# Shifting the attention steps of a fused four-layer kernel by one slot in its last stage

## The edit

One table entry per step is new. The steps gate, quads, gate2, v, sim, off, atd, av, w and x3 of the attention (sequence a) are issued one slot earlier; zT, x3T, lg, y and z stay. The steps accT, out, y4 and outb of the tail (sequence t) are issued one slot later. Within a slot nothing changes its order, but steps of a and t meet others than before: y4 now stands in the slot of sim and ahead of it (slot 5), where it stood in the slot of v (slot 4), and outb is issued in slot 7, ahead of av.

```diff
-AT = dict(zT=0, accT=1, out=3, gate=2, y4=4, quads=3, gate2=3, v=4, outb=6, sim=6, off=7, atd=7, av=8, w=9, x3=10, x3T=11, lg=12, y=7, z=11)
+AT = dict(zT=0, accT=2, out=4, gate=1, y4=5, quads=2, gate2=2, v=3, outb=7, sim=5, off=6, atd=6, av=7, w=8, x3=9, x3T=11, lg=12, y=7, z=11)
```

## The program it belongs to

```python
x = L0_attn_x                                    # (8, 512, 128)
x = _layernorm(x + _L0_attn_ref(x, ...))         # linear attention, 8 heads, two inner norms, MLP
x = _layernorm(x + _L0_ffn_ref(x, ...))          # 64 experts, top 8, capacity 64, plus a shared expert
x = _layernorm(x + _L1_attn_ref(x, ...))         # gated attention in groups of 32
x = _layernorm(x + _L1_ffn_ref(x, ...))          # 8 experts of width 256, top 2, all computed

def _L1_attn_ref(x, ...):
    normed = (x - mu) * rsqrt(var + LN_EPS) * ln_w + ln_b
    v, gate = split(silu(normed @ Wh + bh))
    qk = silu(normed @ Wqk + bqk)
    quad_q, lin_q, quad_k, lin_k = [(qk[..., None, :] * qk_w + qk_b)[..., h, :] for h in range(4)]
    sim = einsum('bgid,bgjd->bgij', quad_q, quad_k) / g + t5_rel_bias(rel_table)
    attn = where(causal_mask, 0.0, square(relu(sim)))
    quad_out = einsum('bgij,bgje->bgie', attn, vg)
    lin_out = lin_q @ (sum over earlier groups of lin_k^T v / g)
    return (gate * (quad_out + lin_out)) @ Wout + bout + x

def _L1_ffn_ref(x, Wg, W1, b1, Wo, bo):
    comb = top-2 softmax weights of x @ Wg.T     # (.., 8)
    for e in range(8):
        a, b = split(x @ W1[e].T + b1[e])
        out += ((a * sigmoid(b)) @ Wo.T + bo) * comb[..., e:e+1]
```

## Baseline

| | before |
|---|---|
| time, median of 3 | 850.65 us |
| the profiled execution | 850.09 us, span 848.2 us |
| granted TensorE clock, mean of the span | 0.799 |
| busy: PE / DVE / POOL / ACT | 642.3 / 480.6 / 443.7 / 259.9 us |
| first of the x3 transposes (L812), by pass | 443.6, 488.4, 536.8, 585.2, 636.2, 684.6, 737.0, 785.4 us |
| clock of the stretch 580 to 585 / 585 to 595 / 595 to 650 us | 1.00 / 0.66 / 1.00 |
| clock of the stretch 685 to 690 / 690 to 695 us | 0.56 / 0.50 |
| six expert matmuls of one slot, at clock 1.00 | 1.4 us |

### Its profile

How to read it: one execution, slowest core, us unless ns; L and a number is a source line. 1 busy time by engine, 2 the same in 40 slices (tenths; PEclk the granted TensorE clock), 3 DMA queues, 4 the chain that set the end, 5 groups by cost and what they waited for, 6 DMA issues and landing times.

```text
span 848.2 us, 10274 instructions
## 1 busy us (share of the span) xinstructions
PE 642.3 (76%) x3144; PEld 497.8 (59%) x3144; DVE 480.6 (57%) x1668; ACT 259.9 (31%) x519; POOL 443.7 (52%) x442
## 2 busy tenths in 40 slices
PE   2677777876392518992769899898989989898982
PEld 2565556654241406872547777677767777677752
DVE  0246776676897103444335567665666757566562
ACT  2222222221151102221515253352525335252330
POOL 5414323233367773448543667666586746733561
PEclk9966677777586555555587999998999979999995
DMA  6927322301291220004400203012030300000000
GB/s 156 325 108 310 143 104 78 136 31 31 76 246 24 80 74 22 32 29 153 154 1 1 100 1 112 1 37 76 0 111 0 111 1 9 5 0 14 1 12 13
DMA packets 46909, 61.80 MB, mean 73 GB/s; under 512 B 12851, under 2 KB 39572, under 8 KB 45844
## 3 DMA queue, kind: packets, MB, share of 16 engines
q1 hardware_dynamic: 44308, 56.08, 20.8%
q0 software_dynamic: 2560, 5.23, 2.1%
HBM read 35.10 MB, written 24.13 MB: 70 GB/s over the span
## 4 chain that ended last, share of the span: by engine, by line
PE 49%; DVE 23%; ACT 9%; issue 9%; POOL 5%; DMA 2%; another core or an unknown queue 2%; SPq 1%; POOLq 0%; DVEq 0%; ACTq 0%
PE pair L971 4%; PE pair L698 3%; DVE c_g L567 3%; PE pair L700 3%; PE pair L699 3%; POOL c_acc L346 3%; PE bank L981 2%; DVE cand L1419 2%; DVE keyT L1421 2%; PE bank L806 2%; DVE xw L1374 2%; PE bank L698 2%; ACT c_sg L438 2%; PE bank L793 2%
## 5 line engine op out<-in xcount | busy, mean ns | idle before, releaser
L346 POOL TENSOR_TENSOR c_acc<-c_acc,c_g 128x1024 f32<-128x1024 f32 x56 | 133.1, 2377 | 88.9 <-DVE c_g L567 88.2
L567 DVE SCALAR_TENSOR_TENSOR c_g<-pair,c_comb,c_sg 128x256 f32<-128x256 f32 x224 | 96.5, 475 | 67.0 <-ACT c_sg L438 66.1
L438 ACT ACTIVATE c_sg<-pair 128x512 f32<-128x512 f32 x128 | 76.2, 595 | 154.8 <-PE pair L700 151.1
L698 PE MATMUL pair<-c_w_hi,c_x3h 128*128 128x512 f32 x256 | 113.8, 445 | 5.5 <-DVE c_g L567 5.3
L700 PE MATMUL pair<-c_w_hi,c_x3l 128*128 128x512 f32 x256 | 104.8, 410 | 0.0
L699 PE MATMUL pair<-c_w_lo,c_x3h 128*128 128x512 f32 x256 | 104.8, 409 | 0.0
L698 PEld LDWEIGHTS pair<-c_w_hi,c_x3h 128*128 128x128 f32 x256 | 51.0, 199 | 22.4 <-DVE c_g L567 14.2
L700 PEld LDWEIGHTS pair<-c_w_hi,c_x3l 128*128 128x128 f32 x256 | 50.5, 197 | 12.3
L699 PEld LDWEIGHTS pair<-c_w_lo,c_x3h 128*128 128x128 f32 x256 | 50.9, 199 | 8.1
L1114 POOL DMA_INDIRECT routed_rows<-x1T_all,dest_row x32 | 31.4, 982 | 41.5 <-DVE x1T_all L961 39.1
L1442 DVE TENSOR_TENSOR hexp<-sil,pair 96x128 f32<-96x128 f32 x32 | 9.1, 283 | 69.8 <-ACT sil L953 57.5
(11 more groups left out here) (380 smaller groups left out, 1628.0 us busy)
## 6 DMA issues: line engine op xcount, KB each, us to landing
routed_rows<-rows_all SPq DMA_DIRECT2D x8, 2048.0 KB
c_c<-routed_rows SPq DMA_DIRECT2D x8, 2048.0 KB, 7.8
token_rows<-xw SPq DMA_DIRECT2D x8, 384.0 KB, 2.6
x<-in_L_attn_x SPq DMA_DIRECT2D x8, 256.0 KB, 2.9
base_all<-xw SPq DMA_DIRECT2D x8, 256.0 KB, 3.1
out<-c_outb SPq DMA_DIRECT2D x8, 256.0 KB, 5.1
wgu_late<-in_L_ffn_w_gate SPq DMA_DIRECT2D x4, 480.0 KB, 7.8
wgu_late<-in_L_ffn_w_up SPq DMA_DIRECT2D x4, 480.0 KB, 8.3
```

The costliest lines, as they stand in the source:

```text
L346: g.tensor_tensor(acc, acc, b[f"g{e % 2}"][:, :, :], ALU.add).then_inc(s["acc"], 1)
L438: a_.activation(b[f"sg{q % 2}"][:, :, :], self.pair[q % 2][:, :, H1:2 * H1], SIG).then_inc(s["sig"], 1)
L567: ins = v.scalar_tensor_tensor(out=dst[:, j, :], in0=self.pair[q % 2][:, x, 0:H1], scalar=b[f"comb{uf}"][:, j * E1 + e:j * E1 + e + 1], in ...
L698: t.matmul(dst, w_hi, x_hi, start=start, stop=False)
```

## Timing with the edit

Run time went up by 1.4%.

The changed kernel takes 862.95 us (median of 10 runs, 854.04 to 863.92) where the kernel before takes 850.02 us in the same rounds: a ratio of 1.014, with a 95% interval of 1.0108 to 1.0172. The profiled execution took 859.88 us, its span is 858.1 us, 9.9 us over that of before.

The account below looks back on a forecast made before the run. TensorE was taken as busiest in the last stage, with small gaps. Five passes losing 2.0 us each, one gaining about 1.7 us, made net +8 us; less about 1 us at pass starts, 857.5 us, range 845 to 865.

Parts of the forecast that it names:

- The collision on VectorE: Slots 5 to 7: tail statistics end 4.5 us later, right before the bias addition; TensorE waits 1.7 us at slots 6 and 7.
- The term of the full passes: Five passes with both a tail and a next sequence: rs_a and the transposes 2.0 us later each, 10 us lost.
- that of the pass with no tail: The one pass with experts and attention but no tail: gains about 1.7 us.
- the start of the passes: Start of passes, where the other sequence's transposes move to slot 2: about 1 us taken off the total.
- The GpSimd step: GpSimd waits for the tail's variance, 4.5 us later; its 2.62 us spare is used up, rs_a about 2.0 us late.
- The last attention pass: The attention pass without a next sequence: stays even.
- The way to the other side: Tail statistics only 2.5 us later, covered by GpSimd's 2.62 us spare before rs_a; six passes win about 1.4 us each, 842 us.

## Review

### Why the prediction was right, and what it missed

**The main cause.** The tail's residual and statistics, 3.4 us of VectorE, moved into the slot of the attention's similarity products and ahead of their bias addition. With this one step put back to slot 4 and all else of the change kept, the kernel took 836.48 us, against 862.95 us with the change and about 851 us before. The full pass fell from 50.4 to 48.1 us, where it was 48.4 us before. Most of that, 1.6 of 2.3 us, was won where TensorE had waited for the bias addition. A second cause is an order that the change turned round by itself: the statistics of y came behind the products of av. It cost 1.1 us in a full pass and 2.2 us in the first pass, and it stays with the tail's step put back.

**The direction and the range held.** Forecast were 857.5 us within 845 to 865, slower with a chance of 0.6; the change measured 862.95 us, a ratio of 1.014.

**The collision on VectorE held, with its size.** This step said that the tail's statistics would end 4.5 us later and the bias addition would start right behind. Counted from the pass's z transposes they end at 21.4 us where they ended at 16.8 us, 4.6 us later, and the bias addition follows within 0.2 us. TensorE was to wait 1.7 us at slot 6 and 1.7 us at slot 7; it waits 1.46 and 1.30 us (0.63 before, at slot 8). The projection, forecast at about the same time, starts 0.6 us later, 32.0 us into the pass instead of 31.4. The Trainium skill, page PSUM — Partial Sum Buffer, section Engine vs sequencer instructions, says that the queues of ScalarE, VectorE and GpSimd are strict FIFO. The trace agrees: in the pass shown the matmuls that the bias addition reads start by 617.8 us, but it starts at 621.21 us, behind statistics that it does not need.

**The term of the full passes held, that of the pass with no tail only by the clock.** Five full passes were to lose 2.0 us each; they lost 1.98 to 2.06 us where the clock fell in neither trace or for as long in both. The sum took off another 1 us for the start of the passes: the waits there did fall by 1.1 us (7.7 us against 4.0 and 2.6), but that is already inside the 2.0 us a pass. The pass with no tail was to gain 1.7 us and gained 1.31 us in the two traces. Compared at the same granted clock (0.87, with the kernel in which only the tail was moved, 43.80 against 43.49 us) it gained 0.3 us: the projection starts 1.4 us earlier in it, and the way from there to the transposes is 1.1 us longer (8.07 against 6.95 us). So the nearness of 1.31 to 1.7 is luck.

**The GpSimd step was right in size and only half right in cause.** rs_a, GpSimd's inverse deviation of the normed output, was to come 2.0 us later because GpSimd waits for the tail's variance. It starts 37.5 us into the pass, against 35.6 us before, 1.9 us later. But the variance is one of two holds. With GpSimd taking the variance only after the sum of the next sequence, the way from the projection to the transposes was still 8.06 us (8.28 with the change, 6.95 before): of the 1.3 us, only 0.2 came back. With the statistics of y also put ahead of the products of av it was 6.95 us and the kernel took 843.19 us. What the prediction missed is that the statistics of y stayed in slot 7 (the entry y=7) while av moved from slot 8 to slot 7. VectorE takes the products of av first within a slot, so the statistics of y, from which GpSimd's norm chain starts, went behind them. With either hold alone rs_a would have been late, so the 2.0 us came out although their stated cause carries little of them by itself.

**What that missed order did elsewhere.** The first attention pass has no experts and no tail, so the collision can't touch it. It was not in the sum, and its transposes came 1.76 us later in the trace, with a wait of 7.1 us where it had been 4.9 us. With the statistics of y put ahead this wait is 4.9 us again. The last attention pass was forecast even and lost about 0.6 us. The stretch after it is 1.75 us shorter, which was not in the sum either; about 0.6 us of that is schedule and the rest clock (mean 0.87 against 0.82 before).

**The size of the whole fell short.** The forecast was +7 us; the medians differ by 12.9 us, the two profiled executions by 9.9 us. At equal clock the schedule gives an estimated 12.0 us: 10.1 from the full passes, 2.2 from the first and 0.6 from the last attention pass, less 0.3 in the pass with no tail and 0.6 at the end. What the forecast lacked is thus mainly the 2.2 us of the first pass, 1.4 us that the pass with no tail did not gain, and the 1 us taken off for the starts of passes. One profile of each kernel can't say how the clock moved the medians.

**The way to the other side that the prediction named was not taken, and no run shows it.** It was that the tail's statistics come only 2.5 us later, GpSimd's spare covers them, and six passes win 1.4 us each, 842 us. The statistics came 4.6 us later. Putting the tail's step back one slot made them 1.7 us later than before and gave 836.48 us, but its full passes are only 0.3 us shorter than before, not 1.4, as the statistics of y still stand behind the products of av; about half of its gain between the profiled executions is falls of the clock (1.6 us against 6.6).

**Both halves of the shift lose.** With only the tail one slot later the kernel took 857.63 us, with only the attention one slot earlier 858.41 us. In both the tail's work sits in the slot right before the similarity products, and TensorE waits 0.85 us for the bias addition and 2.5 us for the sum for av in each full pass. The slots' distance is not the reason: with the whole change and only the tail's residual and statistics put back, these too sit right before the similarity products, and the first wait is gone and the second 0.9 us. There the tail's output matmuls stand behind the value matmuls and the tail's last norm (1.36 us of VectorE) behind the sum, and the tail's statistics end 18.5 us into the pass instead of 20.0 us as with the attention alone. These two orders were read from the traces and not tried one at a time.

### What to carry to other kernels

In a hand-placed pipeline, moving a group of steps by one slot also changes the order of steps that did not move, on every engine that takes its program in order. Before such a move, list for each engine which steps now share a slot and which stands first, and put a long step of one stream (here 3.4 us) where the other stream is waiting for a different engine. A wait on a second engine may be held twice; removing one hold showed 0.2 us here, and removing both 1.3 us in each full pass. And a time can move by as much as the schedule does through the clock alone, so compare equal passes at equal clock before putting a difference down to the schedule.

### What the runs showed of the hardware that was not expected

Where and how long the granted clock fell moved the time by amounts of the size of the schedule's. In the changed kernel, the clock over three stretches: the end of a full pass, from its normed output's transposes to the next z transposes, and two such ends with a fall (the columns are the stretch, its us, PE busy and instructions, clock, DMA share, GB/s):

```profile
640.17:650.38 10.21, 9.63 (x46) 1.00 0.00 0
690.58:704.73 14.15, 14.02 (x46) 0.64 0.00 0
744.97:758.21 13.24, 12.78 (x46) 0.74 0.00 1
```

The same 46 matmuls take 10.2 us at 2.4 GHz and 14.15 and 13.24 us where the clock stood at 1.2 GHz for part of them. Both falls begin within 2 us behind the transposes' wait of 1.5 to 1.6 us, yet the same wait stands ahead of the end of pass that stayed at 1.00, so this wait alone doesn't decide it. In the passes from the third on the falls cost about 6.6 us in the trace of before, 7.0 us in that of the change, 1.6 us with the tail's step put back, 3.0 us with variance and statistics both moved, and nothing with the variance moved alone. The last of these kernels has full passes of 50.2 us, 1.8 us longer than before, and yet a median of 852.47 us against 851.76 us. The Trainium skill, page TensorE: Matmul & The Clock Gate, section What's actually happening, says that the clock is set by how busy TensorE has recently been. Falls behind waits fit that, but the same wait had no fall behind it in an equal pass, and what decided between the two was not found.

Up to the first transposes of the normed output the traces differ too, by 3.8 us between the kernel before (443.60 us) and the one with only the tail moved (439.81 us), where nothing had been changed. The difference is again the clock: from the first z transposes on, this stretch took 35.8 us at a mean of 0.71 in the one and 32.4 us at 0.82 in the other. Part of the differences above is of that kind.
